# A second engine that fetches rows one by one: ScalarE takes one tile in each of four chunks of a graph layer

**Profile.** One profiled execution on the slowest core, in us unless ns is written; L12 is line 12 of the kernel. 1 busy time (PEld: TensorE's weight loads), 2 busy tenths in 40 slices (PEclk: granted clock), 3 DMA queues, 4 the chain that ended last, 5 costly groups with the idle time before them and its releaser, 6 DMA issues. The chain is left out here.

```text
span 1256.0 us, 23791 instructions
## 1 busy us (share of the span) xinstructions
PE 1054.9 (84%) x5375; PEld 793.0 (63%) x5375; DVE 876.6 (70%) x2352; ACT 567.2 (45%) x1525; POOL 853.4 (68%) x881
## 2 busy tenths in 40 slices
PE   0249787787877788784688999999999999999998
PEld 0137554454545455452356888888888888888877
DVE  7717744544544454432788999999999999999972
ACT  4100111111111111112465777777777777777763
POOL 2577777777777777773777677677767767767700
PEclk9768988978978888888688999999999999999999
DMA  8473555545555454555877878787887887788700
GB/s 245 136 224 98 160 159 155 158 135 158 147 147 154 138 159 133 159 148 180 289 244 236 245 237 236 243 245 232 243 254 229 239 254 235 235 251 241 208 30 25
DMA packets 119994, 240.11 MB, mean 191 GB/s; under 512 B 22754, under 2 KB 70019, under 8 KB 119864
## 3 DMA queue, kind: packets, MB, share of 16 engines
q0 software_dynamic: 53312, 163.76, 44.4%
q1 hardware_dynamic: 66552, 74.84, 18.9%
HBM read 213.32 MB, written 25.19 MB: 190 GB/s over the span
## 5 line engine op out<-in xcount | busy, mean ns | idle before, releaser
L597 POOL DMA_INDIRECT gather_region<-kv_tab,src_e x416 | 432.0, 1038 | 183.6 <-issue 113.8
L567 POOL DMA_INDIRECT gather_region<-h_tab,src_e x412 | 396.4, 962 | 134.4 <-issue 88.4
L1682 PE MATMUL ps<-gather_region,wide_region 128*128 128x256 f32 x824 | 262.9, 465 | 86.9 <-DMA gather_region<-h_tab,src_e 86.6
L1682 PEld LDWEIGHTS ps<-gather_region,wide_region 128*128 128x128 f32 x824 | 178.4, 230 | 164.0 <-issue 139.0
L1901 PE MATMUL ps<-wide_region,slot_region 128*128 128x264 f32 x832 | 209.1, 398 | 3.3 <-ACT slot_region L711 1.3
L1826 PE MATMUL ps<-final_region,slot_region 128*128 x1248 | 174.8, 285 | 25.3 <-DMA final_region<-q_tab 13.2
L1901 PEld LDWEIGHTS ps<-wide_region,slot_region 128*128 128x128 f32 x832 | 152.5, 193 | 33.0 <-issue 9.3
L1826 PEld LDWEIGHTS ps<-final_region,slot_region 128*128 128x128 bf16 x1248 | 122.7, 100 | 63.6 <-issue 35.4
L1263 DVE TENSOR_TENSOR wide_region<-gather_region,ps 128x512 f32<-128x512 f32 x208 | 138.9, 676 | 21.6 <-PE ps L1826 14.8
L1270 DVE TENSOR_REDUCE logits<-wide_region 128x16 f32<-128x512 f32 x208 | 137.3, 670 | 1.1
L707 ACT ACTIVATE wide_region<-iota_j,loc_e 128x128 f32<-128x128 f32 x416 | 132.2, 396 | 0.0
(11 more groups left out here) (298 smaller groups left out, 1200.6 us busy)
## 6 DMA issues: line engine op xcount, KB each, us to landing
final_region<-q_tab SPq DMA_DIRECT2D x78, 192.0 KB
final_region<-loc_lin SPq DMA_DIRECT2D x104, 128.0 KB, 5.2
final_region<-h_tab SPq DMA_DIRECT2D x512, 1.0 KB
gather_region<-kv_tab,src_e POOLq DMA_INDIRECT x416, 4.0
gather_region<-h_tab,src_e POOLq DMA_INDIRECT x412, 2.8
ux_tab<-slot_region SPq DMA_DIRECT2D x25, 256.0 KB, 2.9
slot_region<-ux_tab SPq DMA_DIRECT2D x25, 256.0 KB, 4.9
kv_tab<-slot_region SPq DMA_DIRECT2D x25, 224.0 KB
```

Source lines behind the costliest of these rows:

```text
L567: pool.indirect_dma_start(G0[:, par * CT + j, :], None, h0_tab, bass.IndirectOffsetOnAxis(src_e[:, t:t + 1], 0)).then_inc(landed[(par * CT ...
L597: pool.indirect_dma_start(KV[:, par * CT + j, :], None, kv_tab, bass.IndirectOffsetOnAxis(src_e[:, t:t + 1], 0)).then_inc(landed[(par * CT ...
L1682: mm(one(sums_a(par), r[t]), A0[:, par, j, :], rows, start=False, stop=True, skip_group_check=True).then_inc(S["l0_mm"], 1)
```

**Timings so far.**

| what | value |
| --- | --- |
| time, median of 3 runs | 1258.14 us (1257.03 to 1260.24) |
| the profiled execution: its own time, and its span | 1257.82 us, 1256.0 us |
| busy, share of the span: TensorE, VectorE, GpSimd, ScalarE | 84%, 70%, 68%, 45% |
| between 300 and 400 us (layer 0): TensorE, GpSimd, VectorE, ScalarE busy | 80.0, 75.9, 46.8, 14.6 us |
| layer-0 gathers: first and last start | 42.3 and 563.7 us, 412 gathers |
| first gather of layer 1 starts | 582.0 us |
| between 150 and 560 us: TensorE's layer-0 multiplications waiting for gathers | 83.5 us |
| in the same stretch: VectorE's first step on the keys (L1126) waiting for TensorE | 128.3 us |
| in the same stretch: TensorE waiting for ScalarE's copy L652 | 0.6 us |

**Computes.**

```python
def _L0_gnn_ref(X, edge_src, edge_dst, edge_val, W, b):
    support = X @ W
    msgs = support[edge_src] * edge_val[:, None]
    out = jax.ops.segment_sum(msgs, edge_dst, num_segments=N_NODES)
    return out + b
...
h = jnp.maximum(_layernorm(x, axis=-1), 0.0)
x = x + _L0_gnn_ref(h, src, dst, edge_weight, L0_gnn_W, L0_gnn_b)
h = jnp.maximum(_layernorm(x, axis=-1), 0.0)
x = x + _L1_gnn_ref(h, edge_index, ...)   # attention over the same edges, then a two-layer network
return x
```

**Change tried.** In chunks 8, 13, 18 and 24 GpSimd now leaves out the last two tiles. SyncE fetches the rows of the last one as before. ScalarE fetches those of the one before it: in each of the first slots it issues three groups of eight rows, one behind the copy of the class sum, one behind the copy of the transposed rows of the slot before, one behind the copy of the transposed sum. Each group loads eight addresses into registers and issues eight DMAs of 1 KB. TensorE forms four more lists of addresses, VectorE copies them, and the buffers SRCX and GX are doubled.

```diff
--- before.py
+++ after.py
@@ -142,8 +142,8 @@
         OB = carve(FIN, at, [4, P])
         assert at[0] <= S4
         at = [0]
-        SRCX = carve(FIN, at, [TG * P], i32)
-        GX = carve(FIN, at, [2, D])
+        SRCX = carve(FIN, at, [2, TG * P], i32)
+        GX = carve(FIN, at, [2, 2, D])
         assert len(XC) <= TG
         at = [0]
         LIVE, KEY, LOCM = [carve(FIN, at, [TG, P]) for _ in range(3)]
@@ -303,7 +303,7 @@
         def landed_a(c, pair):
 
             x = [k for k in XC if k % 2 == c % 2 and k <= c] if pair == CT // 2 - 1 else []
-            return 32 * (c // 2 + 1) - 16 * len(x)
+            return 32 * (c // 2 + 1) - 32 * len(x)
 
         xin_in = [sem(f"xin_in{k}") for k in range(2)]
         kv_st = [sem(f"kv_st{k}") for k in range(2)]
@@ -450,13 +450,13 @@
                     if r % P == 0:
                         sp.wait_ge(x_in[0], 16 + 16 * P * n)
                         ge(sp, S["l0_mm"], CT * (XC[n - 2] + 1) if n > 1 else 0)
-                    sp.load(row_regs, SRCX[0:1, r:r + 8])
+                    sp.load(row_regs, SRCX[0:1, 0, r:r + 8])
                     for i in range(8):
-                        q(GX[r % P + i:r % P + i + 1, n % 2, :],
+                        q(GX[r % P + i:r % P + i + 1, 0, n % 2, :],
                           h0_tab[bass.ds(sp.snap(row_regs[i], min_val=0, max_val=N - 1), 1), :]
                           ).then_inc(x_in[0], 16)
 
-            sp.wait_ge(S["b1_ready"], 2)
+            sp.wait_ge(S["b1_ready"], 3)
             sp.wait_ge(S["masks_ready"], 1)
             for k in range(NC):
                 fetch_rows(k)
@@ -561,7 +561,7 @@
                 par = c % 2
                 for j in range(CT):
                     t = CT * c + j
-                    if j == CT - 1 and c in XC:
+                    if j >= CT - 2 and c in XC:
                         continue
                     ge(pool, S["l0_mm"], t - 2 * CT + 1)
                     pool.indirect_dma_start(G0[:, par * CT + j, :], None, h0_tab,
@@ -658,12 +658,36 @@
                 act.wait_ge(S["sl_left"], 2 * k + 1)
                 A_(Q3[:, k % 2, D:2 * D], QR, ACT.Copy).then_inc(S["sl_bits"], 1)
 
+            row_regs = [act.alloc_register(f"act_row{k}") for k in range(8)]
+
+            def fetch_rows(r):
+
+                if r >= P * len(XC):
+                    return
+                n = r // P
+                if r % P == 0:
+                    act.wait_ge(x_in[1], 16 + 16 * P * n)
+                    ge(act, S["l0_mm"], CT * (XC[n - 2] + 1) if n > 1 else 0)
+                act.load(row_regs, SRCX[0:1, 1, r:r + 8])
+                for i in range(8):
+                    act.dma_start(GX[r % P + i:r % P + i + 1, 1, n % 2, :],
+                                  h0_tab[bass.ds(act.snap(row_regs[i], min_val=0, max_val=N - 1), 1), :]
+                                  ).then_inc(x_in[1], 16)
+
             act.wait_ge(S["rows_ready"], 2)
+
+            act.wait_ge(S["b1_ready"], 3)
+            act.wait_ge(S["masks_ready"], 1)
+            act.wait_ge(S["loc_st"], 16)
+            act.wait_ge(S["brk_st"], 16)
             for k in range(NC - 2):
                 slot_sum(k)
+                fetch_rows(XROWS * k)
                 if k > 0:
                     slot_rows_across(k - 1)
+                fetch_rows(XROWS * k + 8)
                 slot_across(k)
+                fetch_rows(XROWS * k + 16)
                 if k > 0:
                     slot_query_bits(k - 1)
                 slot_rows(k)
@@ -1197,7 +1221,9 @@
             def final_weights():
                 dve.wait_ge(S["w_done"], 3)
                 V.tensor_tensor(b1n[:, :], bank(4)[:, 0:FK], b1c[:, :], ALU.add).then_inc(S["b1_ready"], 1)
-                V.tensor_copy(SRCX[0:1, 0:len(XC) * P], bank(5)[0:1, 0:len(XC) * P]).then_inc(S["b1_ready"], 1)
+                for who in range(2):
+                    V.tensor_copy(SRCX[0:1, who, 0:len(XC) * P], bank(5 + who)[0:1, 0:len(XC) * P]
+                                  ).then_inc(S["b1_ready"], 1)
                 for kb in range(2):
                     V.tensor_scalar(W1[:, kb, :], W1[:, kb, :], g1c[:, kb:kb + 1], None, ALU.mult)
                     V.tensor_scalar(DG[:, kb, :], ident[:, :], g1c[:, kb:kb + 1], None, ALU.mult)
@@ -1675,10 +1701,10 @@
                     if t % 2 == 0:
                         pe.wait_ge(landed[(par * CT + j) // 2], landed_a(c, j // 2))
                     rows = G0[:, par * CT + j, :]
-                    if j == CT - 1 and c in XC:
-
-                        pe.wait_ge(x_in[0], 16 + 16 * P * (XC.index(c) + 1))
-                        rows = GX[:, XC.index(c) % 2, :]
+                    if j >= CT - 2 and c in XC:
+
+                        pe.wait_ge(x_in[CT - 1 - j], 16 + 16 * P * (XC.index(c) + 1))
+                        rows = GX[:, CT - 1 - j, XC.index(c) % 2, :]
                     mm(one(sums_a(par), r[t]), A0[:, par, j, :], rows, start=False, stop=True,
                        skip_group_check=True).then_inc(S["l0_mm"], 1)
 
@@ -1753,11 +1779,12 @@
 
                 pe.wait_ge(S["final_in"], 32)
                 pe.wait_ge(S["m_ready"], 5)
-                for n, c in enumerate(XC):
-
-                    t = CT * c + CT - 1
-                    mm(bank(5)[0:1, n * P:(n + 1) * P], ident[0:TP, t % TP:t % TP + 1],
-                       E3[0:TP, t // TP, 1:1 + P, 1], start=True, stop=True)
+                for who in range(2):
+                    for n, c in enumerate(XC):
+
+                        t = CT * c + CT - 1 - who
+                        mm(bank(5 + who)[0:1, n * P:(n + 1) * P], ident[0:TP, t % TP:t % TP + 1],
+                           E3[0:TP, t // TP, 1:1 + P, 1], start=True, stop=True)
                 for m in range(FK):
                     for b in range(2):
                         last = mm(bank(4)[:, m:m + 1], W1[:, b, m * P:(m + 1) * P], be1c[:, b:b + 1],
@@ -1780,7 +1807,7 @@
                     bias_up()
                 if k == 0:
                     pe.wait_ge(S["m_ready"], 5)
-                    pe.wait_ge(S["b1_ready"], 2)
+                    pe.wait_ge(S["b1_ready"], 3)
                 if k >= 0:
                     slot_sum_across(k)
                 if k >= 1:
```

**Predicted.** GpSimd's gathers bound layer 0 (1253 us with four fewer), until ScalarE's ring takes over: about 19 us added, about 5 us regained in each of the last two chunks, leaving 6 to 9, partly set off: 1264 us, range 1251 to 1284.

**After the run.** Run time went down by 0.58%.

| | before | after |
| --- | --- | --- |
| time, median of 5 runs | 1258.14 us (1257.03 to 1260.24) | 1251.70 us (1249.12 to 1253.80) |
| ratio, 95% interval | | 0.9942 (0.9928 to 0.9957) |
| profiled execution: own time, span | 1257.82, 1256.0 us | 1253.80, 1252.0 us |
| last gather of layer 0 starts | 563.7 us | 558.4 us |
| first gather of layer 1 starts | 582.0 us | 578.1 us |

The kernel became faster by 0.4 to 0.7%; a slower one had been forecast. The profiled execution is the slowest of the five after the change, so its trace shows a gain of 4 us. All of that lies in layer 0.

A forecast was written before the change was run, and what follows sets the result against it.

The forecast's parts named there:

- GpSimd's gathers set the pace of layer 0: Layer 0: nothing holds GpSimd back, TensorE waits for gathers; four fewer save 5.0 us, giving 1253 us if still bound there.
- a ring of dependent steps: ScalarE's loop in layer 0: class sum, copies, query conversions, VectorE's normalization and additions, next class sum; three issue groups inside.
- the ring was to need 20.7 us a turn: ScalarE's loop in layer 0 was to take about 20.7 us, over GpSimd's mean of 19.8 us, and take over the pace.
- the 19 us that 21 such turns were to add: In some 21 chunks of layer 0 ScalarE's loop sets the pace, adding about 0.9 us each, about 19 us.
- The 24 rows with their register loads: ScalarE's three issue groups per slot, a load before each: estimated 12.7 us, from SyncE's 11.6 to 13.2 us.
- The rest of the ring: ScalarE's loop without the issues: additions to class sum 1.7, sum 0.42, copies 0.76, conversion to last addition 5.0; about 8.0 us.
- an issue cost of 0.45 us a row or less: Strongest way to the other side: ScalarE's loop needs 19 us, GpSimd keeps the pace, 1253 us; faster overall had 0.33.
- The two queues did not slow each other: Opposite case: ScalarE's and SyncE's issues slow each other to 0.6 us a row, loop over 22 us, time past 1285 us.

**Why the prediction was wrong.**

**What was right.** GpSimd's gathers set the pace of layer 0, one per 1.25 us, and four fewer are worth 4 x 1.25 = 5.0 us. That is the main cause of the measured outcome, 1258.14 to 1251.70 us. With the same fetches on ScalarE, but GpSimd gathering all the tiles that it gathered before, the kernel took 1257.22 us (ratio 1.000, 0.9986 to 1.0013); with the four gathers left out, no fetch on ScalarE, and SyncE's rows multiplied in place of the missing ones, 1251.06 us (0.9954, 0.9939 to 0.9969).

**What was right in kind.** ScalarE's issues do stand in a ring of dependent steps, from one class sum over VectorE's normalization and additions to the next. After the change TensorE waited, between 150 and 560 us, 61.2 and 23.1 us for two of ScalarE's steps, and only 9.1 us for gathers, against 83.5 us before. A fourth group of eight rows in each slot took the kernel to 1280.88 us in one run, slower than before the change, with a turn of 20.3 us on the mean: the ring does become the limit when it is longer than GpSimd's chunk.

**The step that failed: the ring was to need 20.7 us a turn, more than GpSimd's 19.8 us a chunk.** It needed 18.5 us in the turn read in detail and 18.7 us on the mean once the early slots were past, less than GpSimd's 19.6 us. So the 19 us that 21 such turns were to add did not come about. Two terms were too large. The 24 rows with their register loads were set at 12.7 us from SyncE's 11.6 to 13.2 us; on ScalarE they took 11.2 us, eight issues in 3.1 us with up to 0.6 us ahead of them. The rest of the ring was set at 8.0 us from rows of the kernel before; it took 7.3 us, mostly since these rows held a wait of 0.5 us for TensorE's layer product, which the third group of issues now covers. Together that is 2.2 us, in a sum that put the ring only 0.9 us above GpSimd's chunk. The forecast named an issue cost of 0.45 us a row or less as the way to 1253 us; with register loads it was about 0.47 us a row, and with the shorter rest that was enough.

**What the forecast missed beside it.** The ring was in fact over GpSimd's pace in the first slots, at 20.0 to 20.6 us a turn, 1.7 us of it VectorE's clearing of layer 1's sums and the gap ahead of it. Before the change the first three turns had taken 11 to 14 us each, so the class sums fell 20 us behind those of before within the first four slots. This cost nothing that shows: with the same fetches and all the gathers of before the kernel fell 19 us behind, and took the time of before. GpSimd runs up to two chunks ahead, so it kept gathering, and the later turns, 18.7 us on the mean, had made up the lag by slot 21. Here only what was left of a lag at the end of the layer counted.

**What stays open.** The interval of the ratio gives a gain of 5.4 to 9.1 us (1258.14 x 0.0043 and 0.0072), a little over the 5.0 us of four gathers; with the gathers left out alone it gives 3.9 to 7.7 us, which holds them. Against 17 further runs of the kernel before, median 1257.34 us, the change gains 5.6 us. The traces, one of each kernel, show less: with all gathers layer 1 started at 582.0 us (before) and 582.4 us (with ScalarE's fetches), with four fewer at 578.1 us (the change) and 579.1 us (no fetches), which is 2.8 to 4.4 us earlier. From there to the end it took as long after the change as before (673.9 and 674.0 us). The stretch from the last gather to layer 1 varied from 18.2 to 21.2 us among these four without following ScalarE's fetches; what sets it was not looked into. Whether anything beyond the gathers helped isn't shown.

**What to carry to other kernels.**

Moving work to an engine that is mostly idle cost nothing that shows here, as long as one turn of the ring of dependent steps in which it stands stayed shorter than a chunk of the engine that sets the time (18.7 against 19.6 us); work out that turn, not the engine's busy share. An added group costs its length less the wait that it covers, so read each place's idle time first: a group of 3.8 us cost 1.6 us where the engine waited in any case. Where the two paces lie within the error of the sum, as here, give both outcomes like chances, and remember that buffers ahead of the slower engine forgive a lag that is made up before the end.

**What the runs showed of the hardware.**

A row of 1 KB with its address in a register is issued by ScalarE in 0.21 us and by SyncE in 0.23 us (medians of 512 each), one about every 0.4 us within a group of eight. Ahead of each group one instruction loads the eight addresses into registers. On ScalarE it took 0.55 to 1.19 us, median 0.74 us (64 loads). It starts as the copy ahead of it starts, so that only part of it shows as a gap: in the slot shown above the loads took 0.55, 0.81 and 0.80 us, and the gaps from the copy's end to the first issue are 0.32, 0.61 and 0.60 us. The Trainium skill, "DMA: Bandwidth & Descriptors", section "Latency and other measured facts", gives about 600 ns as the floor of a register load; the trace about agrees, its shortest load, 0.55 us, being a little below.

The two queues did not slow each other: SyncE's 24 rows took 12.0 and 13.2 us in two slots after the change, within its 11.6 to 13.2 us before. The Trainium skill, "DMA: Bandwidth & Descriptors", section "Issuing engines are not separate DMA queues", says that issuing from several engines saves only the time to issue; the gain here is of that kind: the rows are still transferred, and what is saved is GpSimd's 1.25 us for each of four gathers.

TensorE's granted clock rose between 150 and 560 us from a mean of 0.84 to 0.92 of its full 2.4 GHz (the mean is over time at this level and at the lower one, 1.2 GHz), and its layer-0 multiplications went from 465 to 400 ns in the whole execution. Before the change TensorE stopped for single gathers in this stretch; after it, it worked in longer runs behind ScalarE. That these longer runs raised the clock fits but is not shown by itself. The groups of the profile's page, before and after (count; busy us, mean ns; idle before):

```profile
L1682 PE MATMUL ps<-gather_region,wide_region 128*128 128x256 f32 x824 | 262.9, 465 | 86.9 <-DMA gather_region<-h_tab,src_e 86.6
```

```profile
L1708 PE MATMUL ps<-gather_region,wide_region 128*128 128x256 f32 x816 | 209.0, 400 | 16.7 <-DMA gather_region<-h_tab,src_e 11.6
```

The clock went with the fetches and did not carry the gain: with the fetches on ScalarE and all the gathers of before, it was 0.90 in that stretch and a multiplication took 408 ns, yet the time was that of before; with the gathers left out and no fetches it was 0.86 and 459 ns, and the gain was there.
